# Decay exponents across the two tiles of a sequence from broadcast rows and a bias, and the decay chain of the set-up in one piece

### What is the reference?

```python
A = -jnp.exp(A_log)
dt = jax.nn.softplus(dt + dt_bias)
Abar = (dtc * A).transpose(0, 3, 1, 2)
A_cs = jnp.cumsum(Abar, -1)
Lmat = jnp.exp(_segsum(Abar))              # exp(cs[l] - cs[s]) for s <= l, else 0
scores = jnp.einsum('bclhn,bcshn->bhcls', C_c, B_c)
Y_diag = jnp.einsum('bhcls,bcshp->bclhp', scores * Lmat, xdt)
```

### Which lines change?

For the across block the exponent no longer comes from a matmul. The running sum of tile 1, counted from the end of tile 0 on (`cs2`), is stored in float32 to DRAM, loaded for the 8 heads of a group and one sequence as rows broadcast to all 128 partitions (512 KB), and ScalarE takes exp(-row + bias), where the bias is the running sum of the source token on its partition (`cs_tok`, two transposes on TensorE and one copy in the set-up). The differences are two matmuls of 256 columns in one bank, and successive pairs take the two `lmat` banks in turn.

```diff
             def differences(g, q):
-                banks = pair_banks()
...
-                if q >= 1 or not isinstance(g, int) or g >= 1:
-                    pe.wait_ge(exp_done, QS * g + q)
+                if q == 0 and not (isinstance(g, int) and g == 0):
+                    pe.wait_ge(exp_done, QS * g)
+                if q >= 2:
+                    pe.wait_ge(exp_done, QS * g + q - 1)
                 l_rows, s_rows = cs_l[b % 2], cs_s[b % 2]
-                pe.matmul(banks[:, 0:2 * SEQ], lhsT=s_rows[:, p, 0, :],
-                          rhs=l_rows[:, p, 0:2, :, :].rearrange("r c i l -> r (c i l)"), start=True, stop=True)
-                pe.matmul(banks[:, 2 * SEQ:2 * BLK], lhsT=s_rows[:, p, 1, :],
-                          rhs=l_rows[:, p, 2, :, :].rearrange("r i l -> r (i l)"), start=True, stop=True) \
-                    .then_inc(l_ready, 1)
+                for c in range(2):
+                    mm = pe.matmul(pair_bank(q)[:, c * SEQ:(c + 1) * SEQ], lhsT=s_rows[:, p, c, :],
+                                   rhs=l_rows[:, p, c, :, :].rearrange("r i l -> r (i l)"), start=True, stop=True)
+                mm.then_inc(l_ready, 1)
...
-            def exponential(g, q):
+            def exponential(g, q, mix_free):
+                b, p = q // PAIRS, q % PAIRS
+                if p == 0:
+                    act.wait_ge(across_loaded[b % 2], 16 * (2 * g + b // 2 + 1))
+                act.wait_ge(y_ready, mix_free)
+                for i in range(2):
+                    h = HEADS * (b // 2) + HG * g + 2 * p + i
+                    h = slice(h, h + 1) if isinstance(g, int) else bass.ds(h, 1)
+                    act.activation(mix[q % MIXES][:, 1, i, :], across[b % 2][:, 2 * p + i, :], ACT.Exp,
+                                   bias=cs_tok[:, b % 2, h], scale=-1.0)
                 act.wait_ge(l_ready, QS * g + q + 1)
-                act.wait_ge(y_ready, QS * g + (q + 1 if q else MIXES))
-                pair = pair_banks()
-                act.activation(mix_all[:, q % MIXES, :], pair, ACT.Exp, scale=-1.0).then_inc(exp_done, 1)
+                act.activation(mix[q % MIXES][:, 0:3:2, :, :], pair_bank(q).rearrange("p (c i l) -> p c i l", c=2, i=2),
+                               ACT.Exp, scale=-1.0).then_inc(exp_done, 1)
```

The broadcast loads stand beside the loads of the parts, and wait for exp instead of for the matmul:

```diff
+            def load_across(g, b):
+                h = slice(HG * g, HG * g + HG) if isinstance(g, int) else bass.ds(HG * g, HG)
+                sp.dma_start(across[b % 2][:, :, :].rearrange("p h l -> p (h l)"),
+                             cs_x_dram[b, h, :].rearrange("h l -> (h l)").partition_broadcast(P)) \
+                    .then_inc(across_loaded[b % 2], 16)
...
                     if b < 2 or next_group:
-                        sp.wait_ge(l_ready, QS * g + PAIRS * (b + 1))
+                        sp.wait_ge(exp_done, QS * g + PAIRS * (b + 1))
```

To make room, the output weights are loaded straight into `wo_nw` after the group's last output projection, and GpSimd scales them there in place, at step 2 of their own group instead of at the end of the group before:

```diff
-                    sp.wait_ge(wo_scaled, g + 1)
-                    sp.dma_start(wo_raw[:, :, :], w_out[g + 1]).then_inc(wo_loaded, 16)
...
+                if next_group:
+                    sp.wait_ge(misc_ready, misc_no(g, "oa", BATCH - 1) + 1)
+                    sp.dma_start(wo_nw[:, :, :], w_out[g + 1]).then_inc(wo_loaded, 16)
...
+                    if q == 2:
+                        scale_out_weights(g, k, turn)
...
-                pool.wait_ge(misc_ready, misc_no(g, "oa", BATCH - 1) + 1)
-                scale_out_weights(g + 1, 1 - k, turn + k)
```

In the set-up the decay chain, without the across parts, stands in one piece behind the taps of four units, and the order of group 0's units and gates on TensorE and ScalarE changes (`FIRST_ACT`):

```diff
-            for u in range(CONV_U):
+            for u in range(TAPS_AHEAD):
                 taps(0, 0, u)
-                for i in (2 * u, 2 * u + 1):
-                    if i < PIECES:
-                        cs_piece(i)
+            for i in range(PIECES):
+                cs_piece(i)
+            assert steps[0] == CS_STEPS, steps[0]
+            for u in range(TAPS_AHEAD, CONV_U):
+                taps(0, 0, u)
...
-FIRST_ACT = [("u", 0), ("u", 1), ("u", 2), ("u", 3), ("g", 0), ("g", 1), ("u", 4), ("s", 0), ("u", 5), ("g", 2),
-             ("u", 6), ("s", 1), ("g", 3), ("u", 7), ("g", 4), ("u", 8), ("s", 2), ("u", 9), ("g", 5), ("u", 10),
-             ("s", 3), ("g", 6), ("u", 11), ("g", 7), ("s", 4), ("s", 5)]
+FIRST_ACT = [("u", 0), ("u", 1), ("u", 2), ("u", 3), ("g", 0), ("g", 1), ("u", 4), ("g", 2), ("u", 5), ("g", 3),
+             ("u", 6), ("s", 0), ("u", 7), ("s", 1), ("g", 4), ("g", 5), ("g", 6), ("g", 7), ("u", 8), ("u", 9), ("s", 2),
+             ("u", 10), ("s", 3), ("u", 11), ("s", 4), ("s", 5)]
```

More of the change, by code:

```diff
@@ L79 @@
 ROWS = HEAD_ROW[1] + 2 * NPART
+CS_STORES = 8
+CS1_STEPS = 19
 MISC = ([("x0", 0), ("x1", 0), ("s", 0)]
@@ L98 @@
 IN_SBUF, ON_ACT = ROOTS[0][1], ROOTS[1][1]
-SQ_STEPS, MAX_STEPS, DT_STEPS, SIM_STEPS, CS_STEPS = 3, 4, 5, 8, 24
+SQ_STEPS, MAX_STEPS, DT_STEPS, CS_STEPS, SIM_STEPS = 3, 4, 5, 16, 19
+TAPS_AHEAD = 4
 V_SEQ, V_NORM, V_EXP, V_ROUTE = 2, 3, 17, 21
 PIECES = 3 + 2 * NPART
-FIRST_ACT = [("u", 0), ("u", 1), ("u", 2), ("u", 3), ("g", 0), ("g", 1), ("u", 4), ("s", 0), ("u", 5), ("g", 2),
-             ("u", 6), ("s", 1), ("g", 3), ("u", 7), ("g", 4), ("u", 8), ("s", 2), ("u", 9), ("g", 5), ("u", 10),
-             ("s", 3), ("g", 6), ("u", 11), ("g", 7), ("s", 4), ("s", 5)]
+FIRST_ACT = [("u", 0), ("u", 1), ("u", 2), ("u", 3), ("g", 0), ("g", 1), ("u", 4), ("g", 2), ("u", 5), ("g", 3),
+             ("u", 6), ("s", 0), ("u", 7), ("s", 1), ("g", 4), ("g", 5), ("g", 6), ("g", 7), ("u", 8), ("u", 9), ("s", 2),
+             ("u", 10), ("s", 3), ("u", 11), ("s", 4), ("s", 5)]
 FIRST_UNITS = [CONV_U + i if what == "g" else i for what, i in FIRST_ACT if what != "s"]
@@ L120, in sem @@
             return ctx.enter_context(nc.semaphore(name))
-        cs_l_dram = nc.dram_tensor("cs_l_dram", (BATCH, NPART, 2, HEADS // 2, BLK), BF16, kind="Internal").ap()
+        cs_l_dram = nc.dram_tensor("cs_l_dram", (BATCH, NPART, 2, HEADS // 2, SEQ), BF16, kind="Internal").ap()
         cs_s_dram = nc.dram_tensor("cs_s_dram", (BATCH, NPART, HEADS, SEQ), BF16, kind="Internal").ap()
+        cs_x_dram = nc.dram_tensor("cs_x_dram", (BATCH, HEADS, P), F32, kind="Internal").ap()
         x_hi = sb("x_hi", [P, KT, TOK], F32R)
@@ L134, in bass_mixer_moe_kernel @@
         xdt = [sb(f"xdt{k}", [P, 2, GCH]) for k in range(2)]
-        cs_l = [sb(f"cs_l{k}", [ROWS, PAIRS, 3, 2, P], BF16) for k in range(2)]
+        cs_l = [sb(f"cs_l{k}", [ROWS, PAIRS, 2, 2, P], BF16) for k in range(2)]
         cs_s = [sb(f"cs_s{k}", [ROWS, PAIRS, 2, P], BF16) for k in range(2)]
+        across = [sb(f"across{k}", [P, HG, P]) for k in range(2)]
+        cs_tok = sb("cs_tok", [P, 2, 2 * HEADS])
         mix_all = sb("mix_all", [P, MIXES, 2 * BLK])
@@ L145, in bass_mixer_moe_kernel @@
         sq_sum = [sb(f"sq_sum{k}", [P, SEQ]) for k in range(2)]
-        wo_raw = sb("wo_raw", [P, XT, DM])
         wo_nw = sb("wo_nw", [P, XT, DM])
@@ L184, in bass_mixer_moe_kernel @@
         cs2 = head_rows(5, 2 * P)
-        rest2 = conv[1][:, 5 * HALF + 2 * P:5 * HALF + 4 * P]
-        part_l = y_all[:, :, :].rearrange("h k c -> h (k c)")[:, 0:2 * NPART * BLK // 2] \
+        part_l = y_all[:, :, :].rearrange("h k c -> h (k c)")[:, 0:2 * NPART * SEQ // 2] \
             .bitcast(BF16).rearrange("h (b k l) -> h b k l", b=2, k=NPART)
@@ L219, in bass_mixer_moe_kernel @@
         cs_stored = sem("cs_stored")
+        across_loaded = [sem("across_loaded0"), sem("across_loaded1")]
+        cs_tok_set = sem("cs_tok_set")
         cs_loaded = [sem("cs_loaded0"), sem("cs_loaded1")]
@@ L307, in unit_bank, with pair_bank @@
             return lmat[:, u - 2 * SPLIT_T, :] if 2 * SPLIT_T <= u < CONV_U else proj[:, u % 2, :]
-        def pair_banks():
-            return lmat[:, :, :].rearrange("p a c -> p (a c)")[:, 0:2 * BLK]
+        def pair_bank(q):
+            return lmat[:, q % 2, :]
         def x1_bank(b):
@@ L347, in _ @@
             sp.dma_start(dnw[0][:, :, :], d_norm[0]).then_inc(dnw_loaded[0], 16)
-            sp.dma_start(wo_raw[:, :, :], w_out[0]).then_inc(wo_loaded, 16)
+            sp.dma_start(wo_nw[:, :, :], w_out[0]).then_inc(wo_loaded, 16)
             sp.dma_start(acc[:, :, :], x_rows).then_inc(acc_loaded, 16)
@@ L371, in _ @@
                              neg_s[r0:r0 + HEADS, :, :, :]).then_inc(cs_stored, 16)
-            sp.wait_ge(cs_stored, 6 * 16)
+                sp.dma_start(cs_x_dram[b0:b0 + 2, :, :].rearrange("b h l -> h b l"),
+                             cs2[r0:r0 + HEADS, :].rearrange("h (b l) -> h b l", b=2)).then_inc(cs_stored, 16)
+            sp.wait_ge(cs_stored, CS_STORES * 16)
             sp.wait_ge(rows_copied, 2 * 16)
-            cs_l_rows = cs_l_dram.rearrange("b k i p (c l) -> b i k (p c) l", c=3)
+            cs_l_rows = cs_l_dram.rearrange("b k i p (c l) -> b i k (p c) l", c=2)
             cs_s_rows = cs_s_dram.rearrange("b k (p i) (c l) -> b i k p c l", i=2, c=2)
             def load_cs(g, b):
-                p, n = PAIRS * g, 3 * PAIRS
+                p, n = PAIRS * g, 2 * PAIRS
```

(75 more changed lines are left out.)

### What does the profiler show before the change?

The page is one execution under the profiler, slowest core; times in us unless marked ns, Lnnn a source line. Parts: engine busy times, 40 slices in busy tenths (PEclk is TensorE's granted clock), DMA queues, the critical chain, the costliest instruction groups (busy, mean ns, idle before and its releaser), DMA issues.

```text
span 663.9 us, 10987 instructions
## 1 busy us (share of the span) xinstructions
PE 609.0 (92%) x3485; PEld 430.1 (65%) x3485; DVE 453.4 (68%) x766; ACT 394.9 (59%) x532; POOL 432.0 (65%) x373
## 2 busy tenths in 40 slices
PE   3987999999998999999998999999999999989986
PEld 1655567855786567855676557865677567757655
DVE  6796985299724985289734985289735985287845
ACT  4876655666565655666566655766566654752422
POOL 4264899459971799548981799548982899514401
PEclk9998999999998999999999999999999999999979
DMA  8320201020000201020010201020010102900001
GB/s 276 98 64 2 76 3 43 0 75 5 8 37 3 77 3 42 1 74 5 1 43 3 77 3 42 0 75 4 2 43 2 34 3 50 207 5 1 1 0 64
DMA packets 13704, 25.81 MB, mean 39 GB/s; under 512 B 6276, under 2 KB 9732, under 8 KB 13264
## 3 DMA queue, kind: packets, MB, share of 16 engines
q1 hardware_dynamic: 13360, 23.77, 12.8%
q10 hardware_dynamic: 288, 1.31, 0.5%
HBM read 22.21 MB, written 2.03 MB: 37 GB/s over the span
## 4 chain that ended last, share of the span: by engine, by line
POOL 30%; issue 29%; PE 26%; DVE 10%; ACT 2%; DMA 1%; POOLq 1%; SPq 0%; DVEq 0%; ACTq 0%
PE proj L480 10%; POOL y_all L1497 9%; POOL conv L1471 8%; PE misc L571 7%; POOL sq_half L1505 5%; POOL w_lo L1485 4%; DVE conv L1059 2%; PE proj L605 2%; POOL rstd L1513 1%; DMA conv<-xT 1%; POOL sq_sum L1508 1%; POOL wo_nw L1460 1%; PE misc L552 1%; DVE mix_all L1161 1%; DVE mix_all L1088 1%
## 5 line engine op out<-in xcount | busy, mean ns | idle before, releaser
L1471 POOL TENSOR_TENSOR conv<-conv,shifted 128x506 f32<-128x506 f32 x96 | 160.3, 1672 | 121.2 <-DVE conv L1059 120.9
L1088 DVE TENSOR_TENSOR mix_all<-mix_all,score 128x768 f32<-128x768 f32 x112 | 122.5, 1094 | 55.3 <-ACT mix_all L915 55.0
L480 PE MATMUL proj<-x_hi,w_hi 128*128 128x512 f32 x264 | 117.1, 443 | 14.6 <-DVE conv L1059 12.5
L915 ACT ACTIVATE mix_all<-lmat 128x768 f32<-128x768 f32 x112 | 90.3, 807 | 45.3 <-PE lmat L523 45.2
L1059 DVE SCALAR_TENSOR_TENSOR conv<-proj,taps,conv 128x510 f32<-128x510 f32 (+1 forms) x152 | 112.7, 742 | 2.7
L571 PE MATMUL misc<-wo_nw,y_all 128*128 128x256 f32 x448 | 104.4, 383 | 3.9 <-DVE score L1079 3.9
L480 PE MATMUL proj<-x_hi,w_lo 128*128 128x512 f32 x264 | 104.8, 397 | 0.0
L480 PE MATMUL proj<-x_lo,w_hi 128*128 128x512 f32 x264 | 104.1, 394 | 0.0
L871 ACT ACTIVATE conv<-proj,taps 128x512 f32<-128x512 f32 x76 | 58.9, 775 | 69.7 <-PE proj L480 69.5
L571 PEld LDWEIGHTS misc<-wo_nw,y_all 128*128 128x128 f32 x448 | 83.4, 190 | 20.8 <-DVE score L1079 7.1
L1497 POOL TENSOR_TENSOR y_all<-y_all,gate 128x256 f32<-128x256 f32 x112 | 96.0, 864 | 0.0
(11 more groups left out here) (217 smaller groups left out, 991.1 us busy)
## 6 DMA issues: line engine op xcount, KB each, us to landing
w_raw<-w_in SPq DMA_DIRECT2D x14, 640.0 KB, 4.4
wo_raw<-w_out SPq DMA_DIRECT2D x8, 512.0 KB, 4.4
conv<-w_v SPq DMA_DIRECT2D x4, 512.0 KB, 8.4
w_raw<-w_o SPq DMA_DIRECT2D x4, 512.0 KB, 15.9
w_raw<-w_in ACTq DMA_DIRECT2D x2, 640.0 KB, 7.1
conv<-xT SPq DMA_DIRECT2D x2, 512.0 KB, 7.4
acc<-x_rows SPq DMA_DIRECT2D x1, 1024.0 KB, 7.2
cs_l<-cs_l_dram SPq DMA_DIRECT2D x64, 9.0 KB
```

What stands on the lines that cost most here:

```text
L480: mm = pe.matmul(unit_bank(n, u), lhsT=w[:, j, k, :], rhs=x[:, k, half * HALF:(half + 1) * HALF], start=(i == 0), stop=(i == len(parts) - 1))
L915: act.activation(mix_all[:, q % MIXES, :], pair, ACT.Exp, scale=-1.0).then_inc(exp_done, 1)
L1088: dve.tensor_tensor(mix[q % MIXES][:, :, :, :], mix[q % MIXES][:, :, :, :], score[b % 2][:, :].rearrange("p (c l) -> p c l", c=3).unsqueez ...
L1471: pool.tensor_tensor(dst, dst, src, ALU.add).then_inc(conv_done, 1)
```

### How long did it take before?

| | |
|---|---|
| time, median of 3 runs | 662.29 us (661.92 to 664.61) |
| the profiled execution, own time | 665.68 us |
| its span | 663.9 us |
| mean granted TensorE clock | 0.987 |
| busy: TensorE / VectorE / ScalarE / GpSimd | 609.0 / 453.4 / 394.9 / 432.0 us |
| idle of TensorE that a matmul ended, largest: first load of x | 10.4 us |
| next: VectorE's taps | 12.5 us in 16 waits, 1.3 at most |
| DMA bytes moved | 25.81 MB, 39 GB/s over the span |

### Faster or slower?

Change in run time: +3.5%.

The changed kernel takes 687.49 us (median of 4 runs, 685.6 to 688.69) against 662.24 us before on the same chip: a ratio of 1.0351, 95% interval 1.0319 to 1.0384. It is 3.5% slower. The profiled execution took 687.86 us, with a span of 686.1 us and a mean granted TensorE clock of 0.968.

A forecast was written before the change was run, and what follows sets the result against it. TensorE was taken to bound the kernel, busy 72.14 of a group's 75 us. The sum was 662.3 - 13.4 (fewer columns) - 1 (second bank) + 3 (delays) - 1 (set-up) = 650 us, 8 in 10 between 644 and 657.

The forecast's parts named there:

- The gain on TensorE: Difference matmuls: each of 128 pairs streams 512 columns instead of 768, worth about 0.105 us a pair, 13.4 us in all.
- the second bank: Differences: one can start while the exponent of the pair before reads the other bank; 1 us more gained.
- The price of ScalarE's work: ScalarE's exponents: a pair costs 1.2 us instead of 0.81, 6 us per group; short ones about 0.3 us each.
- they delay the oldest tap ... now and then: I charge 3 us: Short exponents on ScalarE can run ahead, delaying the oldest tap, VectorE's taps and units' banks only now and then; 3 us lost.
- strongest way to the other side: Extra 0.4 us a pair (51 us) reaches TensorE for a third of pairs, or broadcast loads land late; near 666 us.
- The broadcast loads, which the forecast feared: 32 loads of 512 KB, asked for four pairs ahead; might land late behind weight loads and eat the gain, near 666 us.
- The 1 us forecast for the set-up: Set-up: decay chain in one piece loses VectorE steps but may starve TensorE; net 1 us gained.

### Why was the prediction wrong?

The forecast was 650 us, faster; the measured time is 687.5, slower.

**The main cause: two more instructions in ScalarE's order for each pair.** The exponents of the across block, 128 columns each, stand on ScalarE between a unit's first tap and the exponent that VectorE waits for. With them left out and all else of the change in place, the kernel took 667.8 us, 0.2% over before instead of 3.5%; groups 1 to 6 fell from 464.2 to 446.2 us, 18.0 us of the span. Two such exponents added alone to the kernel before made it 2.6% slower, there in larger part by waits for the single pair of banks. In the changed kernel the path is ScalarE, then VectorE's mixing, then what stands behind the mixing in VectorE's order (the `xdt` and scores that free banks, the taps that free unit banks), then TensorE: its three waits for VectorE grew from 17.4 to 38.0 us.

Lengths of the steps of group 3, from the starts of the difference matmuls (us; "both" is the changed kernel without the short exponents and with GpSimd's scaling of the output weights cut to 4 of 256 columns). In group 3 the granted clock stays at its full level and no turn of the loop starts, as in group 5; such a group is called undisturbed:

| step | before | after | short exponents left out | both |
|---|---|---|---|---|
| 0 | 2.75 | 2.05 | 2.06 | 2.05 |
| 2 | 1.99 | 2.65 | 1.88 | 1.88 |
| 5 | 3.89 | 4.99 | 4.92 | 4.40 |
| 9 | 4.16 | 4.64 | 3.75 | 3.74 |
| 12 | 5.39 | 6.18 | 5.57 | 5.58 |
| the other 11 together | 55.56 | 54.83 | 54.45 | 54.48 |
| the group | 73.74 | 75.34 | 72.63 | 72.13 |

The short exponents cost 2.7 us of this group, in steps 2, 9 and 12 above all.

**The gain on TensorE was right where nothing waits.** The forecast took 0.105 us a pair from the 256 columns fewer. A step without a wait takes 1.88 us instead of 1.99. That a whole group without both costs is 1.61 us shorter, nearly 16 x 0.105, is in part luck. Eleven steps give 1.08 us. Step 0, before which a difference matmul had waited 0.44 us for the exponent of the pair before, gives 0.70: in the undisturbed groups the second bank was worth more than its forecast of 1 us for the whole kernel suggests. Steps 5 and 12 take 0.51 and 0.19 us back as longer waits for VectorE, and steps 2 and 9 give 0.11 and 0.42, in a kernel whose ScalarE has less to do than before.

**The price of ScalarE's work was right.** The forecast had about 0.4 us a pair, 6 us a group. In step 1 of an undisturbed group, the two short exponents and the long one last 1.18 us from the first start to the last end, where the one exponent took 0.81; in group 3 ScalarE was busy 5.3 us more. One short exponent was put at about 0.3 us; its record lasts 0.395 us, and a pair of them 0.69, so the next starts 0.3 us after the first. The Trainium skill, in "ScalarE: Activation LUTs", section "What ACT_TABLE_LOAD costs", has about 280 ns plus 0.833 ns a column for an activation with a per-partition bias, with about 93 ns of overlap back to back. That would be 387 ns for 128 columns and 294 ns from start to start, an estimate from that page; the trace agrees with 395 and 295.

**The step that failed: "they delay the oldest tap ... now and then: I charge 3 us".** It was argued from averages, 54 of 73 us busy, and from the short exponents needing no matmul, so that they could run ahead. In this kernel's order they do not: they stand behind the first tap, for whose input ScalarE then sits idle (1.27 us in step 4 of group 3), and behind the exponents of the pair before. In step 1 of group 3, from the difference matmul to the mixing, the changed kernel takes 2.35 us, and 1.49 with the short exponents left out. The waits fall in the same steps of every group, not now and then. The 3 us charged were 18.0 us for groups 1 to 6, by leaving the exponents out (a kernel with 0.2 us a pair less on ScalarE than before, so the figure is rather high). The forecast did name this as its strongest way to the other side, with a third of the pairs' 51 us arriving, 17 us, which is about what came; it gave being slower a chance of 0.06, and its 666 us had none of the costs below in it. Putting the two short exponents ahead of the first tap was not tried.

**A cost that was not in the sum: the output weights' scaling on GpSimd at step 2.** At the end of a group no mixing lay beside it; asked for at step 2, it lies over VectorE's work, whose mixing took 1.46 us instead of 0.95. Cut to 4 of 256 columns it gave back 5.4 us in groups 1 to 6 and brought the ratio from 1.035 to 1.026. In "SBUF — State Buffer", section "SBUF: two separate sides", the Trainium skill says that VectorE, when it reads two inputs from SBUF, and a GpSimd instruction that reads SBUF share one port pair as an exclusive lock: the one that starts first holds it for its whole instruction. The mixing has two such inputs, and the trace agrees in the direction. By that rule the mixing at 456.08 us would wait for the scaling to end at 456.73 and take 1.60 us, an estimate from the page and the two rows; it took 1.46.

Together the two costs are 22.1 us of groups 1 to 6: without both, these groups take 442.1 us, 7.2 under before.

**Another one: the order of the loads.** The broadcast loads, which the forecast feared, are harmless: with 30 of the 32 left out the kernel was as slow as with them (1.034). But the moved load of the output weights held back 4 MB of experts' weights by 32 us, into the last group. With short exponents and scaling out of the way, asking for the experts' weights first took 663.4 to 658.0 us.

**The 1 us forecast for the set-up did not come.** The first difference came at 50.5 us instead of 54.5, but the first unit of group 1 only 1.1 us earlier, as it waits for GpSimd's `w_lo`. TensorE ran out of units and waited 3.9 us for a copy on VectorE, and the granted clock then fell to its 1.2 GHz level. These are the 14 us behind it, before and after:

```profile
48.00:62.00 14.00, 9.84 (x52) 6.76 (x50) 7.35 (x9) 9.81 (x13) 7.61 (x5) 0.88 0.01 3
```

```profile
48.00:62.00 14.00, 10.97 (x37) 8.54 (x38) 5.89 (x10) 8.41 (x13) 4.25 (x3) 0.51 0.00 1
```

The unit at 56.4 us took 2.7 us at that clock, where it took 1.5 before, and the early start was gone. What the new set-up is worth by itself was not tried; with both costs taken out, group 1 began at 130.0 us against 130.3 before. What lengthened the part behind the last group by 2.0 us is open.

### What carries over to other kernels?

Before work goes from the bounding engine to one with room on average, find the step where that engine's output is on the way back to the bounding engine, and see what stands in front of it in its order: an instruction that "can run ahead" does so only if it stands ahead in the program's order and the engine is free then. Fewer columns in a matmul are worth their start-to-start time (0.1 us here), while a new short instruction costs mostly its fixed part (0.3 us from start to start here, at 128 columns, and 395 ns by its record where 512 columns took 587). When a buffer is merged to make room, the load and the pass over it move too: check what lies under both in their new places, the other engine's two-input work and the loads queued behind.

### What did the runs show of the hardware?

A dip of the granted clock can cost about as much as the wait in front of it. In group 4 of the changed kernel, TensorE waited 1.44 us for the scores at 406.4 us, and the output projection that followed took 5.41 us; with the same wait in an undisturbed group it took 3.72 and the clock stayed up; what decides between the two is left open. Group 1 had the same dip, and part of it was made up by its end: it took 76.6 us, 1.2 more than an undisturbed one.

VectorE's mixing and GpSimd's addition of the oldest tap lengthen each other, and which of them suffers goes by which starts first. In group 3 of the changed kernel GpSimd started 0.25 us ahead, kept its 1.26 us, and the mixing took 1.83 us instead of 0.95:

```profile
308.60 1.26 POOL L1490 TENSOR_TENSOR conv<-conv,shifted 128x506 f32<-128x506 f32 x1 [0.68 <-DVE conv L1083]
308.85 1.83 DVE L1112 TENSOR_TENSOR mix_all<-mix_all,score 128x768 f32<-128x768 f32 x1 [0.33 <-ACT mix_all L935]
```

At 305.15 us the mixing started 0.16 us ahead and took its 0.95 us, and GpSimd's addition took 1.92.

With the 32 broadcast loads of 512 KB the DMA share of a group rose from 0.09 to 0.17, and with 30 of them left out the time was the same.
